# SyncE spreads h of chunk 1 ahead of chunk 3's write; GpSimd makes step 0's low part between two pairs of chunk 3's gathers

## The chip, the cores and the metric

The kernel runs on all 8 cores of one Trainium2 chip. Each core takes 256 of the 2048 samples, and no data passes between cores. The metric is the device time in microseconds of the slowest core. The engines are TensorE (PE, with its weight loads as PEld), VectorE (DVE), ScalarE (ACT), GpSimd (POOL) and SyncE (SP), which here does nothing but wait and issue DMAs.

## The reference

For every sample 32 rows of 32 values are looked up in 32 tables. A compressed interaction network of three layers runs on them, and a small perceptron follows. Cut to what matters:

```python
def _cin(x, Ws, bs):                       # x: (B, 32, 32)
    h = x
    for i, (W, b) in enumerate(zip(Ws, bs)):
        z = jnp.einsum('bhd,bmd,ohm->bod', h, x, W.reshape(O, H, F))
        z = jax.nn.relu(z + b[None, :, None])
        if i < n_layers - 1:
            h, direct = (z[:, :half, :], z[:, half:, :])
        else:
            direct = z
        directs.append(direct)
    return jnp.sum(jnp.concatenate(directs, axis=1), axis=-1)

e = jnp.stack([tbl_0[ids[:, 0]], ...], axis=1)
z = _cin(e, (W0, W1, W2), (b0, b1, b2))
h = jnp.concatenate([z, dense_ctx], axis=1)
h = jnp.maximum(h @ W_top1 + b_top1, 0.0)
h = jnp.maximum(h @ W_top2 + b_top2, 0.0)
y = h @ W_top3
```

## The kernel before

A core works through 16 chunks of 16 samples; a chunk is 32 features by 512 columns (16 samples of 32 values). For each chunk GpSimd gathers the rows with four indirect DMAs (`gather`, L461) into `XG`. SP writes them to DRAM as `x2` (`write_rows`, L346) and loads them back in rotated and repeated layouts: `XE` and `XL` (`load_early`, `load_late`), `xrepS` (`load_xrep`), `XX` (`load_px`) and `XQ` (`load_xq`). VectorE multiplies a rotated tile by a repeated one, and TensorE multiplies the products with the weights.

Layer 0 of a chunk (L0) gives `h`, which ScalarE writes into `hT_rows` (`h_out`, L774 to L777). SP spreads `h` over the partitions by DMA into `hrepS` (`spread_h`, L398, two issues on L402), and ScalarE copies it into PSUM (`hrep`, L768). Layer 1 (L1) multiplies with it. Chunk 0 alone has its `h` spread by TensorE.

The work is cut into steps -1 to 15 of up to ten slots. In step q, slots 0 and 1 are layer 0 of chunk q+1 and slots 2 to 9 are layer 1 of chunk q. Step 0 takes its slots in the order 2, 3, 0, 1, 4, 5, ... 9. `HOW` gives for each slot how it is multiplied: "w" is one pass over fp32 products (L974, four matmuls of about 0.43 us). Every other slot is split: ScalarE rounds the products to `Phi` (L748), some engine forms the rest `Plo` = P - Phi, and TensorE takes two passes over `Phi` (L968, L969) and later one over `Plo` (L984). "g" has GpSimd make `Plo` (L473), "p" and "v" have VectorE make it (L567); the products of "p" lie in PSUM, those of "v" in SBUF.

Step 0 is "wwwwgwpwvw", so it has one "g" slot, slot 4. TensorE's order from there is fixed: the `Phi` passes of slot 4, slot 5, the `Phi` passes of slot 6, the `Plo` pass of slot 4, the `Plo` pass of slot 6, slot 7, slot 8 with its `Plo` pass, slot 9, and then L0 of chunk 2, eight matmuls whose operand is printed as `P,hid` because layer 0's weights lie in the buffer of `hid1`. L0 of chunk 2 begins only when VectorE has made both of its product tiles, from `XE` and from `pz0`, into which ScalarE has copied `xrepS` (`spread_x`, L762). Ahead of that copy in ScalarE's order stands the rounding of `w2` (L889, `W2hi<-hid`), which waits until SP's load of `w2` (L428, printed `hid<-in_w`) has landed.

SP's order at the start: the writes and loads of chunks 0 to 2, `write_rows(3)`, which waits for the last gather of chunk 3, the load of `w2`, `ones`, `W2f`, then the loop, whose first turn issues `spread_h(1)` and `load_xq(1)`. GpSimd's order: gathers of chunks 0 to 2, the low halves of the weights (L480, L486), a wait for `XE` of chunk 2, four gathers of chunk 3, then its loop: `low_part` of slot 4 of step 0, four gathers of chunk 4, and so on.

Of the kernel before, what the change touches and what calls it, by code (L numbers as in the profile page):

```python
# [19 lines left out]
NQ = B // SB  # L20
# [4 lines left out]
GATHERS = SB * F // 128  # L25
# [24 lines left out]
DIRECT_RING = 3  # L50

HEAD_GATHERS = QUAD * GATHERS


AT_HREP1, AT_PXHI, AT_H, AT_Z0_DIRECT, AT_XREP, AT_HREP0 = 1, 1, 6, 7, 8, 9
# [22 lines left out]
class Slot:  # L78

    def __init__(self, entry, how, step, at):  # L80
# [7 lines left out]
STEPS = {q: [Slot(STREAM[at], HOW[q][at], q, at) for at in (FIRST_STEP if q == 0 else range(len(HOW[q])))  # L88
             if HOW[q][at] != "-"] for q in range(-1, NQ)}
# [85 lines left out]
def slot_of(q, kind, at):  # L175
    return next(x for x in SLOTS if (x.q, x.kind, x.at) == (q, kind, at))
# [24 lines left out]
def build(nc, table, ids, dense_ctx, w0_d, w0x_d, w1_d, w2_d, consts_d, ones_d, spread_d, sel_d,  # L201
          W_top1, b_top1, W_top2, b_top2, W_top3, out):
    ctx = ExitStack()
    with ctx:
# [6 lines left out]
        def sem(name):  # L211
            return ctx.enter_context(nc.semaphore(name))
# [76 lines left out]
        early_loaded = [[sem(f"early{u}_loaded{r}") for r in range(EARLY_RING)] for u in range(2)]  # L289
# [33 lines left out]
        def products_at(x):  # L323
            return pP[:, :, :] if x.how == "p" else P[:, x.place % SLOT_RING, :, :]
# [20 lines left out]
        def _(sp):  # L345
            def write_rows(q):  # L346
                c, k = q % QUAD, q // QUAD
                sp.wait_ge(xg_gathered[c], 16 * GATHERS * (k + 1))
                for copy in range(2):
                    to = bass.AP(tensor=x2.tensor, offset=(2 * q + copy) * F * T, ap=[[128, REP], [T, F], [1, 128]])  # L350
                    sp.dma_start(to, XG[:, c, :]).then_inc(x2_head[c], 16)

            def written(q):
                sp.wait_ge(x2_head[q % QUAD], 32 * (q // QUAD + 1))

            def load_early(q, parts=(0, 1)):
                written(q)
                if q >= EARLY_RING:
                    sp.wait_ge(made, slot_of(q - EARLY_RING, "L1", 5).made)
                for u in parts:  # L360
                    of = bass.AP(tensor=x2.tensor, offset=(2 * q * F + 2 * u) * T,
                                 ap=[[T, F], [SHIFT_S * T, REP], [1, 2 * T]])
                    sp.dma_start(XE[:, q % EARLY_RING, 2 * u:2 * u + 2, :], of).then_inc(
                        early_loaded[u][q % EARLY_RING], 16)

            def load_late(q):
                written(q)
                if q >= LATE_RING:
                    sp.wait_ge(made, slot_of(q - LATE_RING, "L1", 9).made)
                of = bass.AP(tensor=x2.tensor, offset=2 * q * F * T + SHIFT_HALF * T,  # L370
                             ap=[[T, F], [SHIFT_S * T, REP], [1, 4 * T]])
                sp.dma_start(XL[:, q % LATE_RING, :, :], of).then_inc(late_loaded[q % LATE_RING], 16)

            def load_xrep(q):
                written(q)
                if q == 2:
                    sp.wait_ge(made, slot_of(1, "L0", 1).made)
                else:
                    sp.wait_ge(xrep_ready, q - 2)
                of = bass.AP(tensor=x2.tensor, offset=2 * q * F * T, ap=[[T, F], [0, REP], [1, T]])  # L380
                sp.dma_start(xrepS[:, :], of).then_inc(xrep_loaded, 16)

            def load_px(q):
                written(q)
                if q == 1:
                    sp.wait_ge(zeroed, 1)
                if q >= 2:
                    sp.wait_ge(px_made, PX_TURN[q - 2] + 1)
                first = px_rows(q).start
                of = bass.AP(tensor=x2.tensor, offset=2 * q * F * T, ap=[[T, PX_LOADED], [SHIFT_HALF * T, 2], [1, T]])  # L390
                sp.dma_start(XX[first:first + PX_LOADED, :, :], of).then_inc(px_loaded[q % 2], 16)
# [32 lines left out]
            load_early(2)  # L424
            load_px(2)
            load_xrep(2)
            write_rows(3)
            sp.dma_start(w2, w2_d).then_inc(w2_loaded, 16)  # L428
            sp.dma_start(ones[:, :], ones_d).then_inc(ones_loaded, 16)
# [2 lines left out]
            for q in range(NQ):  # L432
                if q:
                    load_late(q)
                if q and q + 2 < NQ:
                    load_early(q + 2)
                if q and q + 2 < NQ:
                    load_xrep(q + 2)
                if q and q + 3 < NQ:
                    write_rows(q + 3)  # L440
                if q + 1 < NQ:
                    spread_h(q + 1)
                if q and q + 1 in PX_STEPS:
                    for chunk in PX_STEPS[q + 1]:
                        load_px(chunk)
                if q + 1 < NQ:
                    load_xq(q + 1)
                if q == 1:
                    load_xq(0)
                if 0 <= q - TOP_LOAD_STEP < TOP_LOADS:  # L450
                    load_top(q - TOP_LOAD_STEP)
# [7 lines left out]
        @block.gpsimd  # L459
        def _(pool):  # L460
            def gather(n):  # L461
                q, b = divmod(n, GATHERS)
                c, k = q % QUAD, q // QUAD
                if k >= 1 and b == 0:
                    pool.wait_ge(x2_head[c], 32 * k)
                nc.gpsimd.indirect_dma_start(XG[:, c, D * b:D * b + D], None, table,  # L466
                                             bass.IndirectOffsetOnAxis(ap=idx[:, n:n + 1], axis=0)
                                             ).then_inc(xg_gathered[c], 16)

            def low_part(x):  # L470
                pool.wait_ge(hi_ready, x.part)
                r = (x.part - 1) % PART_RING
                nc.gpsimd.tensor_tensor(Plo[:, r, :, :], products_at(x), Phi[:, r, :, :].bitcast(F32),  # L473
                                        ALU.subtract).then_inc(low_g, 1)

            def w1_low(half):
                pool.wait_ge(w1_loaded[half], 16)
                pool.wait_ge(w1_hi, 2 - half)
                tiles = slice(8 * half, 8 * half + 8)
                nc.gpsimd.tensor_tensor(W1lo[:, tiles, :], W1f[:, tiles, :], W1hi[:, tiles, :].bitcast(F32),  # L480
                                        ALU.subtract).then_inc(w_lo, 1)

            def w0_low():
                pool.wait_ge(w0_sum, 1)
                pool.wait_ge(w_hi, 1)
                nc.gpsimd.tensor_tensor(W0lo[:, :, :], w0a, W0hi[:, :, :].bitcast(F32), ALU.subtract).then_inc(w_lo, 1)  # L486

            for n, rows in enumerate((hT_rows[H:128, :], h1f_rows[H:128, :], W2f[H:128, :],
                                      W0x[:, :, :].bitcast(F32), z2m[:, :, :, :, :])):
                if n:  # L490
                    pool.wait_ge(rows_cleared, n)
                nc.gpsimd.memset(rows, 0.0).then_inc(rows_cleared, 1)

            pool.wait_ge(idx_ready, 1)
            for n in range(HEAD_GATHERS):
                if n == 2 * GATHERS:
                    pool.wait_ge(picked, 4)
                if n == 3 * GATHERS:
                    pool.wait_ge(xlo1_made, 1)
                    w1_low(1)  # L500
                    w0_low()
                    w1_low(0)
                    pool.wait_ge(early_loaded[0][2], 16)
                gather(n)
            pool.wait_ge(idx_ready, 2)
            for q in range(NQ):
                mine = [x for x in STEPS[q] if x.how == "g"]
                due = list(range(GATHERS * (q + QUAD), GATHERS * (q + QUAD + 1))) if q + QUAD < NQ else []
                for at, x in enumerate(mine):
                    if q == 0:  # L510
                        low_part(x)
                    for n in due[at * len(due) // len(mine):(at + 1) * len(due) // len(mine)]:
                        gather(n)
                    if q:
                        low_part(x)

        @block.vector
        def _(dve):
# [93 lines left out]
            def z2_product(k):  # L612
                if k >= 1:
# [10 lines left out]
            dve.wait_ge(idx_loaded, 16)  # L624
            nc.vector.tensor_tensor(ids_t[:, 0:HEAD_GATHERS], ids_t[:, 0:HEAD_GATHERS],
                                    base.broadcast_to([128, HEAD_GATHERS]), ALU.add).then_inc(idx_ready, 1)
            rest = NQ * GATHERS - HEAD_GATHERS
            nc.vector.tensor_tensor(ids_t[:, HEAD_GATHERS:HEAD_GATHERS + rest], ids_t[:, HEAD_GATHERS:HEAD_GATHERS + rest],
                                    base.broadcast_to([128, rest]), ALU.add).then_inc(idx_ready, 1)
# [648 lines left out]
```

## Time and profile before

| what | value |
|---|---|
| time, median of 3 runs | 315.88 us (313.16 to 331.24) |
| the profiled execution's own time | 314.29 us |
| its span on the slowest core (core 6) | 312.5 us |
| spans of the 8 cores | 305.9 to 312.5 us |
| busy on core 6: PE, DVE, POOL, ACT | 95%, 85%, 73%, 61% |
| PE's longest waits on core 6 | 8.2 us at the start, 4.5 us at 38 us |

The profiler's page is of core 6. Starts are counted from the first instruction of the core; the launch adds 1.8 us to the span (314.29 - 312.5). PE is the bound engine: outside of these two stretches it never waits for as much as 1 us. A timeline row has the start, the duration, the engine, the source line and the tiles written and read.

### The profile page before, as it was taken

How to read it: one execution, taken by the hardware profiler on the slowest of the kernel's cores; microseconds unless marked ns; L12 is line 12 of the kernel's file. 1: busy time of each engine (PE TensorE's matmuls, PEld its weight loads, DVE VectorE, ACT ScalarE, POOL GpSimd, SP SyncE). 2: the span in 40 equal slices, each digit the busy share in tenths (PEclk: the TensorE clock that was granted, in tenths of full speed). 3: DMA queues.
4: the chain of work that ended last, by engine and by line, in shares of the span. 5: the costliest groups of instructions: out<-in, count | busy, mean ns of one | idle time of the engine just before them, and what ended most of it. 6: DMA issues, size and time to landing. Idle time of an engine off the chain costs nothing.

```text
span 312.5 us, 3471 instructions; the slowest of 8 cores (305.9 to 312.5 us)
## 1 busy us (share of the span) xinstructions
PE 295.7 (95%) x1027; PEld 188.2 (60%) x1027; DVE 264.8 (85%) x269; ACT 189.2 (61%) x265; POOL 227.7 (73%) x141
## 2 busy tenths in 40 slices
PE   0899859999999999999999999999999999999997
PEld 0664334566666566656665566566666767676766
DVE  6368968969999999399998998899989996978362
ACT  2446425647677667456865675767748787756532
POOL 4747384988798988576987699789887896963500
PEclk9999969999999999999999999999999999999999
DMA  6442737793789776754978295948683847070000
GB/s 176 137 145 62 198 72 245 225 273 126 243 242 222 232 217 212 196 219 75 373 152 312 50 295 156 313 103 267 157 265 131 265 120 220 2 207 5 0 2 0
DMA packets 24823, 54.00 MB, mean 173 GB/s; under 512 B 4771, under 2 KB 10676, under 8 KB 22756
## 3 DMA queue, kind: packets, MB, share of 16 engines
q1 hardware_dynamic: 21812, 50.53, 53.1%
q0 software_dynamic: 2048, 1.05, 2.7%
q10 hardware_dynamic: 944, 2.20, 2.4%
q8 instruction: 8, 0.13, 0.2%
q14 instruction: 11, 0.09, 0.1%
HBM read 43.80 MB, written 2.10 MB: 147 GB/s over the span
## 4 chain that ended last, share of the span: by engine, by line
PE 78%; DMA 7%; POOL 4%; ACT 4%; issue 3%; SPq 2%; DVE 1%; ACTq 0%; DVEq 0%; POOLq 0%
PE pz L974 32%; PE pz L984 12%; PE pz L968 11%; PE pz L969 11%; DMA XX<-x 5%; POOL XG L466 2%; DMA ids_t<-in_ids 2%; DVE pP L583 1%; ACT Phi L748 1%; PE pz L994 1%; SPq L402 1%; PE pV L1020 1%; PE pV L1019 1%; PE pz L1098 1%; DMA XG<-in_table,ids_t 1%
## 5 line engine op out<-in xcount | busy, mean ns | idle before, releaser
L473 POOL TENSOR_TENSOR Plo<-P,Phi 128x1024 fp32r<-128x1024 f32 x65 | 156.7, 2419 | 40.8 <-ACT Phi L748 39.9
L974 PE MATMUL pz<-P,W1f 128*128 128x512 f32 x228 | 108.1, 600 | 0.0
L748 ACT CAST Phi<-P 128x1024 fp32r<-128x1024 f32 x69 | 72.1, 1048 | 38.8 <-DVE P L561 30.0
L466 POOL DMA_INDIRECT XG<-in_table,ids_t x64 | 63.0, 984 | 22.8 <-issue 10.4
L561 DVE TENSOR_TENSOR P<-XE,hrep 128x1024 f32<-128x1024 f32 x61 | 71.6, 1211 | 2.9 <-issue 2.9
L968 PE MATMUL pz<-Phi,W1lo 128*128 128x512 f32 x142 | 69.7, 491 | 1.0 <-ACT Phi L748 1.0
L974 PEld LDWEIGHTS pz<-P,W1f 128*128 128x128 f32 x228 | 43.6, 191 | 35.1 <-issue 30.0
L561 DVE TENSOR_TENSOR P<-XL,hrep 128x1024 f32<-128x1024 f32 x49 | 58.3, 1211 | 0.0
L969 PE MATMUL pz<-Phi,W1hi 128*128 128x512 f32 x142 | 56.2, 395 | 0.0
L984 PE MATMUL pz<-Plo,W1hi 128*128 128x512 f32 x142 | 46.7, 428 | 4.5 <-POOL Plo L473 4.5
L561 DVE TENSOR_TENSOR P<-XE,pz 128x1024 f32<-128x1024 f32 x28 | 32.9, 1218 | 12.8 <-PE pz L984 6.4
L968 PEld LDWEIGHTS pz<-Phi,W1lo 128*128 128x128 f32 x142 | 26.9, 189 | 17.5 <-issue 11.0
L984 PEld LDWEIGHTS pz<-Plo,W1hi 128*128 128x128 f32 x142 | 26.8, 192 | 13.6 <-POOL Plo L473 5.1
L969 PEld LDWEIGHTS pz<-Phi,W1hi 128*128 128x128 f32 x142 | 26.9, 190 | 12.2 <-issue 7.7
L974 PE MATMUL pz<-P,hid 128*128 128x512 f32 x64 | 29.6, 592 | 0.0
L748 ACT CAST Phi<-pP 128x1024 fp32r<-128x1024 f32 x18 | 18.3, 1015 | 12.5 <-DVE pP L561 12.1
L567 DVE TENSOR_TENSOR Plo<-pP,Phi 128x1024 fp32r<-128x1024 f32 x18 | 22.0, 1222 | 2.0 <-ACT Phi L748 1.8
L768 ACT COPY hrep<-hrepS 128x512 f32<-128x512 f32 x30 | 17.7, 588 | 2.3 <-DMA hrepS<-hT_rows 2.3
L974 PEld LDWEIGHTS pz<-P,hid 128*128 128x128 f32 x64 | 12.0, 189 | 11.1 <-issue 9.9
L561 DVE TENSOR_TENSOR pP<-XL,hrep 128x1024 f32<-128x1024 f32 x15 | 18.3, 1220 | 0.0
L583 DVE TENSOR_TENSOR pP<-XX 128x512 f32<-128x512 f32 (+1 forms) x9 | 12.2, 1350 | 5.6 <-DMA XX<-x 5.5
L756 ACT CAST PXhi<-pP 128x512 fp32r<-128x512 f32 (+1 forms) x9 | 5.3, 585 | 17.8 <-DVE pP L583 16.2
(161 smaller groups left out, 306.4 us busy)
## 6 DMA issues: line engine op xcount, KB each, us to landing
XL<-x SPq DMA_DIRECT2D x16, 1024.0 KB
XE<-x SPq DMA_DIRECT2D x28, 512.0 KB
hrepS<-hT_rows SPq DMA_DIRECT2D x30, 256.0 KB
xrepS<-x SPq DMA_DIRECT2D x14, 256.0 KB
XX<-x SPq DMA_DIRECT2D x15, 192.0 KB
x<-XG SPq DMA_DIRECT2D x32, 64.0 KB
W1f<-in_w ACTq DMA_DIRECT2D x2, 512.0 KB, 7.3
XG<-in_table,ids_t POOLq DMA_INDIRECT x64
```

The costliest lines, as they stand in the source:

```text
L466: nc.gpsimd.indirect_dma_start(XG[:, c, D * b:D * b + D], None, table, bass.IndirectOffsetOnAxis(ap=idx[:, n:n + 1], axis=0)).then_inc(xg_ ...
L473: nc.gpsimd.tensor_tensor(Plo[:, r, :, :], products_at(x), Phi[:, r, :, :].bitcast(F32), ALU.subtract).then_inc(low_g, 1)
L561: nc.vector.tensor_tensor(products_at(x), rotated, other.unsqueeze(1).broadcast_to([128, 2, T]), ALU.mult).then_inc(made, 1)
L567: nc.vector.tensor_tensor(Plo[:, r, :, :], products_at(x), Phi[:, r, :, :].bitcast(F32), ALU.subtract).then_inc(low_v, 1)
L583: nc.vector.tensor_tensor(pP[rows, 0, :], XX[rows, 0, :], XX[rows, 1, :], ALU.mult).then_inc(px_made, 1)
L748: nc.scalar.copy(Phi[:, (x.part - 1) % PART_RING, :, :], products_at(x)).then_inc(hi_ready, 1)
L756: nc.scalar.copy(PXhi[rows, :], px_at(step)).then_inc(pxhi_ready, 1)
L768: nc.scalar.copy(hrep[:, half, :], hrepS[:, half, :]).then_inc(hrep_ready, 1)
L968: nc.tensor.matmul(acc, lo_w[:, first + t, :], Phi[:, r, t, :], start=begins and t == 0, stop=False)
L969: nc.tensor.matmul(acc, hi_w[:, first + t, :], Phi[:, r, t, :], start=False, stop=False)
L974: last = nc.tensor.matmul(acc, whole_w[:, first + t, :], whole[:, t, :], start=begins and t == 0, stop=t == 1 and x.kind == "L1" and x is ...
L984: last = nc.tensor.matmul(acc, hi_w[:, first + t, :], Plo[:, r, t, :], start=False, stop=t == 1 and x.kind == "L1" and x is ends(x.q, "L1"))
```

## The change

`low_part` of step 0's "g" slot leaves GpSimd's loop and is put ahead of gather 14, so after the second of chunk 3's four gathers (12 to 15). GpSimd's wait for `XE` of chunk 2 ahead of these gathers is gone. On SP `spread_h(1)` leaves the first turn of the loop and is put ahead of `write_rows(3)`; it still waits for `h` of chunk 1 and for `hrep`. All other work, its amount and its order are as they were.

```diff
+FIRST_LOW_AT = 3 * GATHERS + 2
@@ SyncE
             load_xrep(2)
+            spread_h(1)
             write_rows(3)
             sp.dma_start(w2, w2_d).then_inc(w2_loaded, 16)
@@
-                if q + 1 < NQ:
+                if q and q + 1 < NQ:
                     spread_h(q + 1)
@@ GpSimd
                     w1_low(1)
                     w0_low()
                     w1_low(0)
-                    pool.wait_ge(early_loaded[0][2], 16)
+                if n == FIRST_LOW_AT:
+                    low_part(next(x for x in STEPS[0] if x.how == "g"))
                 gather(n)
@@
                 for at, x in enumerate(mine):
-                    if q == 0:
-                        low_part(x)
                     for n in due[at * len(due) // len(mine):(at + 1) * len(due) // len(mine)]:
```

## Rows read from the trace of the kernel before

**Rows 1.** Spans and mean granted TensorE clock of the cores.
```profile
core 1: 305.9 us, clock 1.000
core 3: 307.9 us, clock 0.994
core 6: 312.5 us, clock 0.989
```

**Rows 2.** Timeline of PE on core 6: start us, us, engine, line, operation, [idle before <-releaser].
```profile
42.87 2.08 PE L984 MATMUL pz<-Plo,W1hi 128*128 128x512 f32 x4 [4.47 <-POOL Plo L473]
...
51.38 3.60 PE L974 MATMUL pz<-P,hid 128*128 128x512 f32 x8
```

**Rows 3.** Timeline of POOL on core 6.
```profile
29.09 2.35 POOL L480 TENSOR_TENSOR W1lo<-W1f,W1hi 128x1024 fp32r<-128x1024 f32 x1 [1.49 <-ACT W1hi L856]
35.74 0.95 POOL L466 DMA_INDIRECT XG<-in_table,ids_t  x1 [4.30 <-DMA XE<-x]
...
39.50 0.94 POOL L466 DMA_INDIRECT XG<-in_table,ids_t  x1 [0.31 <-issue]
40.47 2.35 POOL L473 TENSOR_TENSOR Plo<-P,Phi 128x1024 fp32r<-128x1024 f32 x1
```

**Rows 4.** Stretches of PE on core 6: us, busy, PEclk, DMA share, GB/s.
```profile
38.00:43.00 5.00, 0.53 (x3) 0.86 0.11 20
43.00:50.00 7.00, 7.00 (x15) 0.62 0.52 122
```

**Rows 5.** Timeline of ACT on core 6.
```profile
33.15 1.04 ACT L748 CAST Phi<-P 128x1024 fp32r<-128x1024 f32 x1 [0.49 <-DVE P L561]
...
36.99 0.68 ACT L777 ACTIVATE hT_rows<-pz,consts 64x512 f32<-64x512 f32 x1
...
46.38 0.62 ACT L889 CAST W2hi<-hid 128x512 fp32r<-128x512 f32 x1 [5.11 <-DMA hid<-in_w]
```

**Rows 6.** Timeline of DVE on core 6.
```profile
40.59 3.32 DVE L567 TENSOR_TENSOR Plo<-P,Phi 128x1024 fp32r<-128x1024 f32 x1
47.57 2.35 DVE L561 TENSOR_TENSOR P<-XE,pz 128x1024 f32<-128x1024 f32 x2 [3.67 <-ACT pz L762]
```

**Rows 7.** Timeline of SP's DMA issues on core 6.
```profile
41.93 1.16 SPq L351 DMA_DIRECT2D x<-XG  x2
43.13 0.49 SPq L428 DMA_DIRECT2D hid<-in_w  x1
...
44.80 1.29 SPq L402 DMA_DIRECT2D hrepS<-hT_rows  x2
```

**Rows 8.** Timeline of PE on core 1.
```profile
38.33 1.20 PE L984 MATMUL pz<-Plo,W1hi 128*128 128x512 f32 x4 [1.45 <-POOL Plo L473]
...
44.94 3.67 PE L974 MATMUL pz<-P,hid 128*128 128x512 f32 x8 [0.58 <-issue]
```

**Rows 9.** Timeline of DVE on core 1.
```profile
42.48 2.35 DVE L561 TENSOR_TENSOR P<-XE,pz 128x1024 f32<-128x1024 f32 x2 [2.17 <-ACT pz L762]
```

**Rows 10.** Timeline of PE on core 3.
```profile
39.20 1.43 PE L984 MATMUL pz<-Plo,W1hi 128*128 128x512 f32 x4 [2.28 <-POOL Plo L473]
...
46.88 3.67 PE L974 MATMUL pz<-P,hid 128*128 128x512 f32 x8
```

**Rows 11.** POOL on core 6: last gather of chunk 2, last gather of chunk 4.
```profile
22.93 0.94 POOL L466 DMA_INDIRECT XG<-in_table,ids_t  x1 [0.30 <-issue]
...
47.54 0.95 POOL L466 DMA_INDIRECT XG<-in_table,ids_t  x1 [0.30 <-issue]
```

**Rows 12.** SP on core 6: chunk 2's and chunk 4's write.
```profile
25.93 1.05 SPq L351 DMA_DIRECT2D x<-XG  x2
...
54.58 1.19 SPq L351 DMA_DIRECT2D x<-XG  x2
```

**Rows 13.** DMA issues of the page: out<-in, engine, operation, count, KB each.
```profile
hrepS<-hT_rows SPq DMA_DIRECT2D x30, 256.0 KB
...
XX<-x SPq DMA_DIRECT2D x15, 192.0 KB
```

## The prediction

> **What bounds the kernel now.** I read the spans of the cores first. Core 6 sets the time with 312.5 us, core 1 needs only 305.9 us with the same program, and its granted clock is full [rows 1]. So something costs the slow cores 6.6 us that core 1 doesn't pay. The waits and the timeline of PE on core 6 show where: PE has ended its last Phi pass at 38.40 (42.87 - 4.47) and stands for 4.47 us until GpSimd's Plo of slot 4 is there at 42.8; from 51.38 it works on L0 of chunk 2 [rows 2]. From there on the cores are alike. From the start of L0 of chunk 2 to the end it is 312.5 - 51.38 = 261.1 us on core 6, 305.9 - 44.94 = 261.0 on core 1, and 307.9 - 46.88 = 261.0 on core 3 [rows 1, 2, 8, 10]. PE is busy all that time but for single waits under a microsecond, so the span is the start of this L0 plus 261.0. That start is what I forecast.
>
> Ahead of it, between PE's restart and L0, lies a fixed block: Plo of slots 4 and 6, slot 7, slot 8, slot 9. Core 1 does it in 44.94 - 0.58 - 38.33 = 6.0 us at the full clock [rows 8]. Core 6 needs 51.38 - 42.87 = 8.5 us [rows 2], because the granted clock was 0.86 of full in 38 to 43 and 0.62 in 43 to 50 [rows 4], a mix of the two levels, 2.4 and 1.2 GHz: it fell while PE stood and came back some microseconds into the work. That costs 2.5 us on core 6. On core 3, whose wait was 2.28 us, it costs 46.88 - 39.20 - 6.0 = 1.7 [rows 10]. Core 1, with a wait of 1.45, pays nothing.
>
> Why is Plo late? Phi of slot 4 is ready at 34.19 [rows 5], but GpSimd first waits 4.30 us for XE of chunk 2, then issues four gathers, and only at 40.47 begins the low part [rows 3].
>
> **GpSimd's part.** The last weight half ends at 31.44 [rows 3]. A gather takes 0.95 us and the next follows after 0.31, so gathers 12 and 13 run from about 31.6 to 33.8. The low part then waits for Phi until 34.19 and takes 2.35 us: Plo at 36.6 instead of 42.8, 6.2 earlier. TensorE wants it at 38.40, so this wait is gone, with 1.8 us to spare. Queued behind the low part are gathers 14 and 15: 36.75 to 37.7 and 38.0 to 38.95. The last gather was through at 40.44 [rows 3], so it moves up by 1.5 us, not by the 4.3 of the removed wait, because 2.35 us of low part and the wait for Phi now stand before it.
>
> VectorE's low part of slot 8 takes 3.32 us now, to 43.91, and about 1.1 of it lies behind the end of GpSimd's low part [rows 3, 6]. In the changed kernel GpSimd has none running at 40.6, so it would be done near 41.8. This is no term of the sum: PE comes to it at about 42.1. The Trainium skill (SBUF — State Buffer, 🔬 SBUF: two separate sides) has an exclusive port pair for which a VectorE operation with both inputs in SBUF and a GpSimd operation contend, one blocking the other whole; by that rule, the trace agrees, and a gather of chunk 4 would be the one held back next.
>
> **What is late next.** Without the wait PE would run through its block and stand before L0 of chunk 2 at 38.40 + 6.0 = 44.4. But L0 needs VectorE's two product tiles. On core 6 they begin at 47.57, after a wait of 3.67 us for ScalarE's copy, and end at 49.92 [rows 6]; that copy stands right behind the rounding of w2, which ended at 47.00 after it had waited 5.11 us for its load [rows 5]; the load is issued at 43.13, behind chunk 3's write at 41.93, 1.49 us after the last gather was through [rows 3, 7]. So there is a second chain: last gather, landing, write, load of w2, ScalarE, VectorE. It is 9.5 us from the last gather to the products (49.92 - 40.44), and hidden today by only 1.5 us. Core 1 shows it bare: PE waits 0.58 us for L0, which starts 0.1 after the products end at 44.83 [rows 8, 9]. The change moves this chain up by 1.5 us only.
>
> **SyncE's part.** h of chunk 1 is there at 37.67 [rows 5], so the two issues of the spread (1.29 us in all [rows 7]) run from about 37.75 to 39.05. The last gather lands at 40.4 at the earliest, so in SP's queue they cost nothing; were h later than 39.1, each further microsecond would push the write and w2. ScalarE's copy of hrepS gains too, but stands behind the copy of xrepS, and isn't late. What the spread does cost is traffic: 2 x 256 KB are now under way [rows 13] while gathers 14 and 15 land, where DMA was 11% busy [rows 4]. The trace doesn't show a gather beside the spread alone. The bounds: no delay; or the landing of chunk 4's last gather, through at 48.49 and not written before 54.58, so up to 6.1 us under three large loads, 4.6 more than 1.49 [rows 11, 12]. In between lies chunk 2: through at 23.87, written at 25.93, 2.06 us beside a load of XX, 192 KB, 0.6 more [rows 11 to 13]. The spread is nearer to this than to over 2 MB, but larger; I take 0.8.
>
> The Trainium skill (DMA: Bandwidth & Descriptors, 🔬 Queues, rings and completion order) has each DMA engine take turns between its queues packet by packet, so that the gather's few packets would not stand behind all of the spread; by that rule the delay would be near 0 and the span 0.8 us shorter. The landing under 6.1 us above speaks against it as the whole truth.
>
> **The sum.** Products of L0 ready: 49.92 - 1.49 (last gather earlier) + 0.8 = 49.2; L0 starts at 49.3, where it was 51.4. PE stands from 44.4 to 49.3, 4.9 us, as long as it stands today. The old gap is not closed but moved behind the block. After a stand of 4.47 us the clock cost 2.5, after 2.28 it cost 1.7 [rows 2, 4, 10]; I take 2.5, now paid within L0 and the slots after it. Span: 49.3 + 261.0 + 2.5 = 312.8 us, against 312.5. The same by changes: the wait -4.5, new wait +4.9, clock -2.5 +2.5, and some 0.1 of rounding. Cores like core 1 lose: their XE landed early, so the removed wait was short, and the low part now delays their gathers; they draw near to core 6. With 1.8 us around the span this is 314.6 us. The profiled execution took 314.29; the median of the runs shown, 315.88, is 1.6 above that, which I leave in the range.
>
> **The rivals.** (a) The clock stays up. PE works without a stop from the Phi passes to 44.4, and the new stand doesn't bring the clock down: 49.3 + 261.0 + 1.8 = 312.1 us, with no delay of the gathers 311.3. For it: core 1 and its two short waits. Against it: 2.28 us were enough on core 3. Chance 0.15.
>
> (b) The other side, slower: gathers 14 and 15 land late behind the spread. Each microsecond of delay is one of span. The forecast breaks even with the time before at a delay of 0.5 us; from 1.5 on it is plainly slower; at the upper bound, 4.6, it is 49.92 - 1.49 + 4.6 + 0.1 + 261.0 + 2.5 + 1.8 = 318.4 us. With half of that, 2.3, it is 316.1. For it: that same landing. Against it: 512 KB are a quarter of what was under way then. Chance 0.2.
>
> (c) The change does all it could be read to do: w2 lands early enough, and L0 starts at 44.4 with the clock up: 305.4 + 1.8 = 307.2 us. Against it: the chain from the last gather is 9.5 us long and starts at 38.95 at best. Chance 0.03.
>
> (d) The forecast: the stand moves from slot 4's Plo to L0's products, the clock falls again. Its own range, with a delay of 0 to 1.5 and a clock cost of 1.7 to 2.8, is 313.0 to 315.6 us. Chance 0.62.
>
> **How the numbers follow.** Below 311.0 lie (c) and a little of (a); above 317.5 the far end of (b) and runs that lie as far above the profiled one as the median did, with (b) on top. So 311.0 to 317.5. A measurement of this kernel can tell about 2% from no change, 6.3 us. Only (c) is faster by that, 0.03, with a little for a combination of (a) and a high time before: 0.04. Slower by 6.3 needs 322 us, beyond (b)'s bound: 0.02. Within 2%: 0.94.
>
> **What would show it.** Right, if on the slowest core PE has no wait for Plo of slot 4, but one of 4 to 6 us before L974 with P,hid, released by VectorE's products; if GpSimd's low part starts near 34.2 and the last gather ends near 39.0; if SP's chunk 3 write starts at 40.4 to 42 with the spread before it; if the granted clock is at its lower level after, not before, this L0 has begun; and if L0's start to the end is 263 to 264 us. The spread of the spans should shrink, core 1 rising to about 310. Wrong, if ScalarE's rounding of w2 waits less than 3 us, if the clock stays up, or if the write starts after 42.5.

## The result, and the profile after

The changed kernel takes 338.38 us (median of 4 runs, 337.9 to 340.54); the kernel before had 323.19 us over its 4 runs (313.16 to 331.24). The ratio given for it, 1.0758, 95% interval 1.0553 to 1.0963, holds the runs at 338.06 and 338.69 us against those at 313.16 and 315.88. The forecast was 314.6 us, 311.0 to 317.5, and no change beyond 2%: the time and the verdict are both wrong.

In an execution on all 8 cores some cores may have a lower granted clock for long: all four runs of the changed kernel had such cores, while of the four runs of before only the two at 330.51 and 331.24 us lie at the level that such runs have. The spans by core of the profiled execution of the changed kernel (us, mean granted clock) show both levels side by side:

```profile
core 0: 314.8 us, clock 0.984
core 1: 310.8 us, clock 0.989
core 2: 336.2 us, clock 0.905
core 3: 334.5 us, clock 0.899
core 4: 336.1 us, clock 0.900
core 5: 335.0 us, clock 0.899
core 6: 311.5 us, clock 0.983
core 7: 312.9 us, clock 0.984
```

Four cores stand at 311 to 315 us, four at 334 to 336, with the same program. The stretches of PE on core 2 (us, busy with count, granted clock, DMA share, GB/s) show what the four longer ones have in common:

```profile
56.00:60.00 4.00, 4.00 (x13) 0.84 0.50 134
60.00:100.00 40.00, 40.00 (x112) 0.81 0.69 183
100.00:200.00 100.00, 100.00 (x287) 0.81 0.67 181
200.00:216.00 16.00, 16.00 (x45) 0.81 0.65 191
216.00:224.00 8.00, 8.00 (x30) 0.94 0.74 200
224.00:300.00 76.00, 76.00 (x273) 1.00 0.63 174
```

PE has no wait in it. From 57 to 218 us it works at 0.81 of the full clock, then at the full clock to the end; in 100 to 200 us it makes 287 matmuls where core 0 makes 340. This is a third value beside the two levels of [rows 4]. Cores 3, 4 and 5 have the same stretch at the same time. The page's own times rise with it: L974's 228 matmuls of 600 ns are L975's of 654 ns.

The start, where the change is, on core 0, one of the four that work at the full clock later. PE:

```profile
38.46 1.10 PE L985 MATMUL pz<-Plo,W1hi 128*128 128x512 f32 x4
39.39 1.88 PE L975 MATMUL pz<-P,W1f 128*128 128x512 f32 x4
...
50.30 6.15 PE L975 MATMUL pz<-P,hid 128*128 128x512 f32 x8 [5.75 <-DVE P L562]
```

The 4.47 us wait for Plo of [rows 2] is gone: the Plo pass follows the Phi passes at once. In its place PE stands 5.75 us before L0 of chunk 2; over the eight cores it is 5.5 to 6.8 us. POOL, SP, ACT and DVE on the same core:

```profile
31.80 1.24 POOL L468 DMA_INDIRECT XG<-in_table,ids_t  x1
33.35 0.95 POOL L468 DMA_INDIRECT XG<-in_table,ids_t  x1 [0.30 <-issue]
34.50 2.39 POOL L475 TENSOR_TENSOR Plo<-P,Phi 128x1024 fp32r<-128x1024 f32 x1 [0.20 <-ACT Phi L749]
37.02 0.96 POOL L468 DMA_INDIRECT XG<-in_table,ids_t  x1
38.29 0.95 POOL L468 DMA_INDIRECT XG<-in_table,ids_t  x1 [0.31 <-issue]
```

```profile
37.92 1.25 SPq L403 DMA_DIRECT2D hrepS<-hT_rows  x2
42.13 1.18 SPq L352 DMA_DIRECT2D x<-XG  x2
43.36 0.49 SPq L430 DMA_DIRECT2D hid<-in_w  x1
```

```profile
46.65 0.62 ACT L890 CAST W2hi<-hid 128x512 fp32r<-128x512 f32 x1 [5.16 <-DMA hid<-in_w]
```

```profile
40.81 1.24 DVE L568 TENSOR_TENSOR Plo<-P,Phi 128x1024 fp32r<-128x1024 f32 x1
47.85 2.35 DVE L562 TENSOR_TENSOR P<-XE,pz 128x1024 f32<-128x1024 f32 x2 [5.80 <-ACT pz L763]
```

The last gather is through at 39.24 and chunk 3 is written at 42.13, 2.89 us later, where it was 1.49 [rows 3, 7]; over the eight cores it is 2.86 to 3.20 us, where it was 1.31 to 1.60. SP's queue is empty from 39.17 on, so it is the landing that is late and not the queue. w2 is issued 1.2 us behind the write, ScalarE waits 5.16 us for it, and VectorE 5.80 us for ScalarE. VectorE's low part of slot 8, 3.32 us before [rows 6], takes 1.24. The granted clock on core 0 falls inside the new stand and comes back 5 us into the work:

```profile
46.00:50.00 4.00, 0.00 (x0) 0.81 0.69 157
50.00:54.00 4.00, 3.70 (x5) 0.50 0.97 244
54.00:58.00 4.00, 4.00 (x12) 0.84 0.66 251
```

### The profile page after: what moved, and what is told of

Read it like the earlier page. It is cut to its first block, busy times and chain, and to the rows that moved or that the text cites. A ratio compares the mean times of both kernels' runs of the same rounds, so it can differ in the third digit from the quotient of the medians.

```text
span 336.2 us, 3471 instructions; the slowest of 8 cores (310.8 to 336.2 us)
## 1 busy us (share of the span) xinstructions
PE 319.6 (95%) x1027; PEld 202.5 (60%) x1027; DVE 264.6 (79%) x269; ACT 190.0 (57%) x265; POOL 227.1 (68%) x141
## 4 chain that ended last, share of the span: by engine, by line
PE 84%; issue 6%; POOL 3%; DMA 2%; SPq 2%; DVE 1%; ACT 0%; POOLq 0%; DVEq 0%; ACTq 0%
PE pz L975 38%; PE pz L985 13%; PE pz L969 12%; PE pz L970 12%; POOL XG L468 3%; PE pV L1021 1%; PE pV L1020 1%; PE pz L995 1%; DMA XG<-in_table,ids_t 1%; PE pV L1030 1%; DMA x<-XG 1%; PE pz L1099 1%; DMA hid<-in_w 1%; PE pz L1044 1%; PE pz L1040 1%
## 5 line engine op out<-in xcount | busy, mean ns | idle before, releaser
L975 PE MATMUL pz<-P,W1f 128*128 128x512 f32 x228 | 119.2, 654 | 0.0
L969 PE MATMUL pz<-Phi,W1lo 128*128 128x512 f32 x142 | 75.1, 529 | 0.0
L975 PEld LDWEIGHTS pz<-P,W1f 128*128 128x128 f32 x228 | 47.2, 207 | 38.9 <-issue 34.5
L970 PE MATMUL pz<-Phi,W1hi 128*128 128x512 f32 x142 | 58.8, 414 | 0.0
L985 PE MATMUL pz<-Plo,W1hi 128*128 128x512 f32 x142 | 48.4, 441 | 0.0
L975 PE MATMUL pz<-P,hid 128*128 128x512 f32 x64 | 34.3, 672 | 5.5 <-DVE P L562 5.5
L969 PEld LDWEIGHTS pz<-Phi,W1lo 128*128 128x128 f32 x142 | 28.9, 204 | 16.7 <-issue 11.1
L970 PEld LDWEIGHTS pz<-Phi,W1hi 128*128 128x128 f32 x142 | 29.0, 204 | 14.1 <-issue 9.6
L975 PEld LDWEIGHTS pz<-P,hid 128*128 128x128 f32 x64 | 13.6, 216 | 18.8 <-issue 17.2
L791 ACT ACTIVATE h<-pz,consts 64x512 fp32r<-64x512 f32 x15 | 10.2, 683 | 23.5 <-PE pz L985 18.0
L778 ACT ACTIVATE hT_rows<-pz,consts 64x512 f32<-64x512 f32 x16 | 10.9, 683 | 13.0 <-PE pz L995 12.0
```

What stands on the lines that cost most here:

```text
L778: nc.scalar.activation(hT, pz0[0:H, :], ACT.Relu, bias=b0t[0:H, :]).then_inc(h_made, 1)
L791: nc.scalar.activation(h1[0:H, :], pz1[0:H, q % 2, :], ACT.Relu, bias=b1t[0:H, :]).then_inc(h1_ready, 1)
L969: nc.tensor.matmul(acc, lo_w[:, first + t, :], Phi[:, r, t, :], start=begins and t == 0, stop=False)
L970: nc.tensor.matmul(acc, hi_w[:, first + t, :], Phi[:, r, t, :], start=False, stop=False)
L975: last = nc.tensor.matmul(acc, whole_w[:, first + t, :], whole[:, t, :], start=begins and t == 0, stop=t == 1 and x.kind == "L1" and x is ...
L985: last = nc.tensor.matmul(acc, hi_w[:, first + t, :], Plo[:, r, t, :], start=False, stop=t == 1 and x.kind == "L1" and x is ends(x.q, "L1"))
```

## The experiments

Two questions: is the long stretch at 0.81 the change's doing, and what does the change cost where it is absent? I call a core undisturbed if its mean granted clock over the execution was 0.97 or more, and compare the mean span of such cores over all runs of a session, which no run's slowest pair can move. Sessions A to D ran one after another on chips numbered 14, 9, 9 and 13, so each kernel is held against the kernel before beside it. How far this measure can be trusted: in session B two sets of runs of the kernel before gave 309.4 and 309.2 us; but e3 and e12, one kernel on two chips, differ from the kernel before by 1.5 and by 2.7.

| kernel | session | undisturbed cores | mean span, us | kernel before beside it |
|---|---|---|---|---|
| changed kernel | first | 14 of 32 | 312.6 | |
| e5, changed kernel again | B | 32 of 64 | 312.5 | 309.4 (58 of 136) |
| e11, changed kernel again | D | 20 of 56 | 312.3 | 309.1 (50 of 88) |
| e1, GpSimd's part alone | A | 28 of 32 | 311.2 | 310.1 (50 of 72) |
| e2, SyncE's part alone | A | 46 of 64 | 313.1 | 310.1 |
| e3, change + w2 first | A | 30 of 40 | 308.6 | 310.1 |
| e12, the same as e3 | D | 38 of 64 | 306.4 | 309.1 |
| e4, change + filled stand | A | 22 of 32 | 312.4 | 310.1 |
| e7, change + w2 late | B | 40 of 64 | 318.6 | 309.4 |

In session C (e8 to e10) every core, of the kernel before too, had a mean clock of 0.92 to 0.96, and runs agreed well; there the ratios of the run times stand, and the mean spans are those of all cores.

**e1, GpSimd's part alone.** SyncE as before:

```diff
-            spread_h(1)
             write_rows(3)
@@
-                if q and q + 1 < NQ:
+                if q + 1 < NQ:
                     spread_h(q + 1)
```

> GpSimd's part alone: no wait for XE, the low part between gathers 13 and 14; SyncE as before. What separates the theories: after the change TensorE stood 5.5 to 6.8 us before L0 of chunk 2, and on some cores the granted clock was 0.81 from about 60 to 220 us. Theory A (the stand before L0 of chunk 2, at the entry to the long busy stretch, brings the clock down for long): here the last gather is as early as after the change but without the spread's traffic beside it, so the stand is about 4 us; the long stretch at 0.81 should show in most executions, 330 to 338 us. Rival B (the changed kernel's runs fell on a disturbed chip, the long stretch has nothing to do with the change): as many such executions as of the kernel before beside it, and 313 to 315 us where there is none. Rival C (the spread's traffic is the cause): no long stretch here, 311 to 313 us.

Two of four runs had a pair of cores at the low clock (4 of 32 cores), the kernel before 5 of 9: theory A, that most would have it, isn't borne out, as far as four runs tell, and rival C, that none would, falls. The others took 316.06 and 316.55 us, where before had 315.36 to 316.81; rival B's 313 to 315 was too low. On core 0 the gathers are through at 37.74 and the write follows 1.28 us later, w2 is issued at 40.23:

```profile
39.02 1.16 SPq L352 DMA_DIRECT2D x<-XG  x2
40.23 0.50 SPq L429 DMA_DIRECT2D hid<-in_w  x1
```

PE stands 4.4 to 5.0 us before L0. So GpSimd's part alone moves the stand; it costs 1.1 us on the average core, and nothing that shows on the slowest.

**e2, SyncE's part alone.** GpSimd as before, `spread_h(1)` ahead of `write_rows(3)`:

```diff
+            spread_h(1)
             write_rows(3)
@@
-                if q + 1 < NQ:
+                if q and q + 1 < NQ:
                     spread_h(q + 1)
```

> SyncE's part alone: the spread of h ahead of chunk 3's write; GpSimd as before. The stand for slot 4's Plo stays, 1.5 to 4.8 us, and L0's products come 0 to 2 us later. Theory A: a long stretch at 0.81 as often as before, else 313 to 316 us. Rival B: the same. Rival C (the spread's traffic): the long stretch in most executions, 330 us and more.

Low cores: 18 of 64, where the kernel before had 22 of 72, though spread over 6 of 8 runs against 5 of 9; counted by cores rival C isn't borne out. The ratio of the runs without such cores is 1.0078, 1.0032 to 1.0125; undisturbed cores are 3.0 us longer, and L0's products came later than the 0 to 2 us that I had expected. Core 2 keeps both waits:

```profile
39.38 1.20 PE L985 MATMUL pz<-Plo,W1hi 128*128 128x512 f32 x4 [2.32 <-POOL Plo L474]
...
49.45 6.43 PE L975 MATMUL pz<-P,hid 128*128 128x512 f32 x8 [4.05 <-DVE P L562]
```

Moving the spread alone is the larger loss, 3.0 us against the 1.1 of e1. It puts 2 x 256 KB ahead of w2, which L0 waits for: from w2's issue to ScalarE's rounding it is now 4.1 to 6.0 us over the eight cores, where the kernel before had 2.8 to 3.9.

**e3, the change with w2's load first.**

```diff
             load_xrep(2)
+            sp.dma_start(w2, w2_d).then_inc(w2_loaded, 16)
             spread_h(1)
             write_rows(3)
-            sp.dma_start(w2, w2_d).then_inc(w2_loaded, 16)
```

> The changed kernel with the load of w2 issued ahead of the spread and of chunk 3's write, some 9 us earlier. ScalarE's rounding of w2 then waits for nothing, the copy of xrepS is through near 42.5, VectorE's products of L0 of chunk 2 near 45, and TensorE's stand shrinks from 5.5 to 6.8 us to 0 to 1 us. Spans: L0 starts near 45.0, plus 261.0: 306 us, 308 us with the launch. Theory A: no long stretch at 0.81 or rarely, 307 to 309 us, faster than both. Rival B: long stretches as often as in the kernel before beside it, with times near 330 there. Rival D (the long stretch comes from the dense work after 60 us, whatever stands ahead): as often as after the change.

PE stands only 0.6 us before L0 on every core; core 0:

```profile
45.48 3.67 PE L975 MATMUL pz<-P,hid 128*128 128x512 f32 x8 [0.61 <-DVE P L562]
```

Yet there were low cores in 4 of 5 runs (10 of 40 cores): theory A falls again. Undisturbed cores are 1.5 us shorter than those of before, 2.6 us longer than the 306 I expected (e12, below, comes to 306.4); PE now meets ScalarE's Phi of step 1 too early, with single waits of 1.4 to 2.4 us, on core 7:

```profile
68.76 0.47 PE L969 MATMUL pz<-Phi,W1lo 128*128 128x512 f32 x1 [2.38 <-ACT Phi L749]
```

**e4, the change with the stand filled.** `FILL` = 20 matmuls whose results are not used, ahead of L0 of chunk 2; cut to the call:

```diff
+                if part == "high" and x is opens(2, "L0"):
+                    fill_stand(FILL)
```

> The changed kernel with 20 more matmuls of 128x512 that TensorE makes while it would stand before L0 of chunk 2 (their results are not used). At the full clock they take 20 x 0.233 = 4.7 us of the stand of 5.5 to 6.8 us, so L0 starts when it did, near 49 to 51. Theory A: the clock stays up, no long stretch, spans 310 to 312, 312 to 314 us. Rival B: long stretches as often as in the kernel before. Rival D: as after the change, 338 us; more work even makes it likelier.

Low cores in 3 of 4 runs; the filled stand doesn't keep the long stretch away either. On core 1 the fill keeps the full clock:

```profile
42.36 5.12 PE L1139 MATMUL pz<-W1hi 128*128 128x512 f32 x20
48.88 3.67 PE L976 MATMUL pz<-P,hid 128*128 128x512 f32 x8 [1.40 <-DVE P L563]
```

Its eight matmuls take 3.67 us, where core 1 of the changed kernel took 5.78, and from L0 to the end it needs 309.9 - 48.88 = 261.0 us, the figure of before. The mean did not fall (312.4), since on three cores L0 started at 51.7 to 52.9; on core 0 w2 took 4.9 us from its issue to ScalarE's rounding. Why it landed so late there is open.

**e5 and e6, the changed kernel and the kernel before again.** No edit.

> The changed kernel once more, in more executions and beside the kernel before on one chip. So far all four of its executions had the long stretch at 0.81 on at least one pair of neighbouring cores (18 of 32 cores), the kernel before in 5 of 9 (22 of 72 cores). Theory A (the change brings the stretch on): again nearly every execution, about half of the cores, 336 to 340 us. Rival B (the stretch comes whatever the kernel): about a third of the cores as in the kernel before beside it, and executions without it at 316 to 318 us, where the kernel before has 315 to 317.

> The kernel before, unchanged, profiled in this place. Both theories: 315 to 317 us where no core has the stretch at 0.81, 330 to 336 where one pair has it. Theory A: about a third of the cores have it; Rival B: as many as with the changed kernel beside it. If a disturbed execution is profiled, its trace shows where the stretch begins: A puts it right behind TensorE's restart, B anywhere.

Medians of 337.76 us (8 runs) against 334.46 (17 runs of before beside it): 1.010. Every run of either kernel had low cores: 32 of 64 with the change, 78 of 136 before it. In e6 they were 58 of 96. Rival B holds here: the stretch comes without the change. Stretches of PE in e6's core 4, the kernel before, which has one:

```profile
20.00:24.00 4.00, 4.00 (x14) 0.93 0.68 247
24.00:28.00 4.00, 4.00 (x11) 0.81 0.27 81
...
46.00:50.00 4.00, 4.00 (x10) 0.68 0.90 177
50.00:100.00 50.00, 50.00 (x136) 0.81 0.66 199
100.00:180.00 80.00, 80.00 (x229) 0.81 0.63 184
180.00:188.00 8.00, 8.00 (x28) 0.93 0.78 260
188.00:300.00 112.00, 112.00 (x399) 1.00 0.61 184
```

and in e5's core 2, the changed kernel:

```profile
100.00:200.00 100.00, 100.00 (x343) 1.00 0.82 215
200.00:208.00 8.00, 8.00 (x26) 0.90 0.58 172
208.00:300.00 92.00, 92.00 (x291) 0.81 0.54 142
```

It begins at about 23 us in one, ahead of any place that the change touches, and at about 204 us, long after every stand, in the other. Cores 0 and 1 of the same execution of e6 enter it at about 54 us, so the place where the changed kernel's cores 2 to 5 enter it is not the change's own either.

**e7, w2 later still.** w2's load after XL of chunk 1:

```diff
                 if q:
                     load_late(q)
+                if q == 1:
+                    sp.dma_start(w2, w2_d).then_inc(w2_loaded, 16)
```

> The changed kernel with the load of w2 issued after XL of chunk 1 instead of ahead of ones: some 3 us later and behind 1 MB of traffic, so TensorE's stand before L0 of chunk 2 grows from 5.5 to 6.8 us to 10 to 14 us. Undisturbed: 4 to 8 us more than the changed kernel, 320 to 325 us. Theory A: the stretch at 0.81 on more than half of the cores, in every execution, 342 us and more. Rival B: as rarely as in the kernel before beside it, about a third of the cores.

PE stands 11.3 to 14.8 us over the eight cores; core 7:

```profile
54.77 6.30 PE L976 MATMUL pz<-P,hid 128*128 128x512 f32 x8 [11.27 <-DVE P L563]
```

```profile
51.12 0.62 ACT L891 CAST W2hi<-hid 128x512 fp32r<-128x512 f32 x1 [10.68 <-DMA hid<-in_w]
```

On average the stand is 12.5 us, 6.2 more than in e5, and undisturbed cores take 318.6 us, 6.1 more than in e5: the chain through w2 sets the time, microsecond for microsecond. Low cores: 24 of 64, fewer than before (78 of 136), with more than twice the stand.

**e8, w2 first in the kernel before; e9, with GpSimd's part; e10, the spread behind the write.** On SyncE e8 and e9 move only w2's load up behind `load_xrep(2)`; e10 is the changed kernel with

```diff
-            spread_h(1)
             write_rows(3)
+            spread_h(1)
             sp.dma_start(w2, w2_d).then_inc(w2_loaded, 16)
```

> The kernel before with one edit: the load of w2 is issued right behind xrepS of chunk 2, ahead of chunk 3's write. If the chain last gather, write, w2, ScalarE, VectorE is what L0 of chunk 2 waits for once slot 4's Plo is early, then here, where Plo stays late, it gives little: the stand for Plo remains (1.5 to 4.8 us), the wait of 0.6 to 0.9 us before L0 on the fast cores goes. Undisturbed cores: 0 to 1 us shorter on average than with the kernel before beside it. Rival: w2's load shares the engines with XE of chunk 2 and delays it and with it the gathers: 1 to 2 us longer.

> GpSimd's part of the change and the early load of w2, with the spread of h where it was before. Both ends of the stand are then gone: slot 4's Plo is ready near 36, L0's products near 45. Undisturbed cores: L0 near 44.5 to 46; then the spread, issued behind chunk 3's write at about 41 and landing 3.5 us later, is the next to be late, as slot 2 of step 1 needs it near 48. If it is not late, 306 to 308 us on an average core; if it is, 308 to 310. Rival (the spread's place was the useful half of the change): 2 us or more longer than the kernel with all three edits, whose undisturbed cores had a mean of 308.6.

> The changed kernel with the spread of h just behind chunk 3's write instead of ahead of it, still ahead of w2's load. If the spread's traffic is what made the last gathers of chunk 3 land 2.9 us after the last was through, instead of 1.3 to 1.5, then here it is 1.5 us again, w2 is issued 1.3 us after the end of the write's issues, so at the same time as after the change or a little earlier, and L0 starts within 0.5 us of where it did: means of 311.5 to 313 on undisturbed cores. Rival (the gathers land late because of what the wait for XE had kept apart, not the spread): still 2.9 us from the last gather to the write, and L0 1.3 us later, 313.5 and more.

e8: 0.999 (0.9958 to 1.0022). With Plo late, the early w2 is worth nothing that shows in the run times, 0.7 us on the average core (321.9 against 322.6), as expected. e9: 0.9951 (0.9921 to 0.9981), and 321.0 us on the average core. The two together are worth 1.6 us there, about what e3 gains with the spread moved as well (1.5; e12 gains 2.7); whether the spread's new place adds anything is not shown, as e3 did not run beside e9. In e9 the spread is next, as its second case had it; PE and ACT on core 0:

```profile
43.39 3.67 PE L974 MATMUL pz<-P,hid 128*128 128x512 f32 x8 [0.61 <-DVE P L561]
47.91 0.49 PE L994 MATMUL pz<-PXc,W0x 128*128 128x512 f32 x1 [0.84 <-DVE PXc L594]
50.34 0.50 PE L968 MATMUL pz<-Phi,W1lo 128*128 128x512 f32 x1 [1.95 <-ACT Phi L748]
```

```profile
45.16 0.59 ACT L768 COPY hrep<-hrepS 128x512 f32<-128x512 f32 x1 [4.31 <-DMA hrepS<-hT_rows]
```

e10: 1.0144 (1.0079 to 1.0209), 328.0 us on the average core. The last gather of chunk 3 is through at 36.46 + 0.95 = 37.41 and the write is at 38.82, 1.41 us later, instead of 2.89 (1.41 to 1.68 over the eight cores):

```profile
36.46 0.95 POOL L468 DMA_INDIRECT XG<-in_table,ids_t  x1 [0.30 <-issue]
```

```profile
38.82 1.16 SPq L352 DMA_DIRECT2D x<-XG  x2
40.08 2.47 SPq L403 DMA_DIRECT2D hrepS<-hT_rows  x2
42.59 0.60 SPq L430 DMA_DIRECT2D hid<-in_w  x1
```

```profile
50.22 5.56 PE L975 MATMUL pz<-P,hid 128*128 128x512 f32 x8 [7.50 <-DVE P L562]
```

So it is the spread's traffic that holds the gathers. But the rest of the expectation missed, L0's start within 0.5 us of where it was. On core 0 the two issues of the spread now take 2.47 us, and w2 starts at 42.59 behind them; over the eight cores it takes 4.0 to 6.1 us from w2's issue to its rounding, where the changed kernel has 2.9 to 4.4, and PE stands 7.3 to 8.7 us. What the gathers gain, w2 loses with the spread right ahead of it, and more: cores take 5.4 us more than before, where the change cost 3.1 us in session B. The change itself did not run beside e10.

**e11 and e12, the change and the best version on one chip.** No new edit.

> The changed kernel a third time, to get its ratio on a chip where runs agree. Forecast from the undisturbed cores of the other sessions (mean 312.5 against 309.6 of the kernel before): 1.007 to 1.012 times the kernel before beside it. Rival, that the change itself costs what the first comparison gave: 1.05 and more.

> The changed kernel with the load of w2 ahead of the spread and of the write, again, beside the changed kernel on one chip. TensorE's stand before L0 of chunk 2 is 0.6 us instead of 5.5 to 6.8. From the undisturbed cores so far (308.6 against 309.6 before and 312.5 after): 0.995 to 0.998 times the kernel before, and 1.2% below the changed kernel. Rival (the stand costs nothing, as other work limits the cores): as the changed kernel.

Medians: before 331.5 us (11 runs), changed kernel 334.58 (7 runs), 1.009; change with w2 first 328.65 (8 runs), 0.991, better than the 0.995 to 0.998 that I expected. Undisturbed cores: 309.1, 312.3 and 306.4 us. The rival for e11, that the change itself costs 5% or more, falls. Low cores were 36 of 56 with the change, 26 of 64 with w2 first, 38 of 88 before.

## Why the prediction was wrong

**The level.** The step that failed is the last sentence of "The sum": "the median of the runs shown, 315.88, is 1.6 above that, which I leave in the range". One of the three runs shown was at 331.24, and I left it out with no reason. The kernel before takes 329 us and more in 17 of 17 runs beside e5 and in 10 of 11 beside e11, when a pair of cores works at 0.81 of its clock for about 160 us. That costs some 20 us: beside e5 the cores of the kernel before took 309.4 us on average where undisturbed and 330.0 where not. So undisturbed and disturbed cores of the same kernel lie further apart than this change moves either. A range for the time had to hold both levels. There is a third: of all cores in sessions A, B and D 26 had a mean clock of 0.85 or less and spans of 344 to 361 us, six of them with the kernel before, and 9 runs took 349 to 363 us. None of these was profiled. Over e5 and e11 and the first four runs, 86 of 152 cores of the changed kernel had the stretch, and 116 of 224 of the kernel before beside e5 and e11. On one chip the change had it less often, on the other more often; that it raises the chance a little is not excluded, and what brings the stretch on stays open. The Trainium skill (TensorE: Matmul & The Clock Gate, Seeing it yourself) describes a peak-current limiter that takes a die to 13/16 of the clock when three of its cores run dense matmuls, and holds it while the load lasts. The 0.81 agrees; but here it took pairs of cores, two of each die in the profiled execution, and let them go at 218 us in the midst of the same load.

**The first ratio.** 1.0758 compares runs at the lower level with runs of before at the upper one. Like with like it is 1.010 and 1.009 in the two repeats, medians without an interval of their own, and +3.1 to +3.2 us on undisturbed cores. The change is slower by 1%, within the 2% that I forecast, on the side of rival (b), and more than the 0.3 us that the sum gave for the slowest core.

**The stand moves, it is not closed.** Right in kind. Plo is ready before PE wants it, L0's products take over, released by ScalarE's copy behind w2. Forecast 4.9 us, measured 5.5 to 6.8. e3 undoes it, with 0.6, and e7 doubles it, so the chain through w2 is shown.

**SyncE's part.** Right that its queue costs nothing, wrong in the size of its traffic. The landing of the last gather: I took 0.8 us of delay, between 0 and 4.6; it is 2.89 - 1.49 = 1.4 on core 0, and e10 gives the 1.41 us landing back. The nearest row, 0.6 beside 192 KB, was too small a load. With 1.4 in the sum the forecast would have been 315.2 us, 0.9 above the time before and not 0.3. What I drew from the arbitration that the Trainium skill describes (DMA: Bandwidth & Descriptors, 🔬 Queues, rings and completion order), a delay near 0, is not borne out here.

**GpSimd's part.** Low part at 34.50, last gather through at 39.24; forecast 34.2 and 39.0. The first gather, right behind the low half of the weights, takes 1.24 us, not 0.95, a few tenths that I missed. VectorE's low part of slot 8 is done at 42.05, near the 41.8 forecast, but no gather of chunk 4 is held back by it, as the prediction had it: in the changed kernel they take 0.94 to 0.96 us beside it on all eight cores, where on core 6 before one took 1.77.

**L0's start.** 49.3 was forecast; undisturbed cores in the profile have 48.8 to 50.9. On core 0 it is 50.3: 0.6 from the landing, the rest from the later gathers and w2.

**The clock after the stand.** 2.5 us was forecast on top of 261.0, and 263 to 264 us in all. The 261.0 stood on cores 1, 3 and 6 alone; over the eight cores of the kernel before it was 260.2 to 263.6. From L0 to the end core 0 needs 314.8 - 50.30 = 264.5, core 1 (L0 at 48.95) 261.9, core 6 (48.78) 262.7, core 7 (50.91) 262.0: 3.5, 0.9, 1.7 and 1.0, none of them within 263 to 264. That it is the clock, core 1 of e4 shows with its 261.0. On three of the four it is less than 2.5. One reason shows on core 1: before, PE was idle for 0.5 us of 60 to 80 us, and now it is busy throughout, so part of the slow start is won back from waits.

**The spread of the cores.** Core 1 rose from 305.9 to 310.8, "about 310" was forecast. That the fast cores lose was right, and it is where most of the 1% comes from. In the two profiles L0 of chunk 2 starts at 44.9 to 51.9 us before and at 48.8 to 50.9 after, on average 1.8 us later (0.9 between e6 and e5): early Plo wins the latest cores 1 us, and the chain through the delayed gathers costs the earliest 4. The rest of the 3.1 us lies behind L0's start, where the clock is paid now: from there to the end it is 262.8 us on average on the four undisturbed cores, and was 261.1. On the slowest undisturbed core the forecast of 312.8 stands against 314.8.

## What to carry to other kernels

When a wait is removed, follow the other inputs of the next instruction back to their issue: here a 256 KB weight load, in a queue behind a wait for gathers, became the bound, and issuing it some 11 us earlier turned a loss of 0.9% into a gain of 0.9%. A bulk transfer moved up isn't free because its queue is idle: it delayed the landing of small gathers by 1.4 us, and they released the chain. And look at every run of before, not at the median: where a kernel has two levels 20 us apart, the range must hold both, and core by core comparison is what shows an effect of 1%.

## What the hardware showed that I had not expected

A stretch of granted clock 0.81 that lasts about 160 us, always on two neighbouring cores (0 and 1, 2 and 3, and so on) or several such pairs, seen to begin at 23, at 54 to 57 and at 204 us, and on core 2 of the changed kernel to begin and to end while PE was never idle; in session A it touched 22 of 72 cores of the kernel before, in session B 78 of 136. Neither a stand of 0.6 us (e3) nor one of 11 us and more (e7) changed that in a way that the runs can tell. And an issue on SP can slow down when there is traffic ahead of it: the spread's two issues took 1.25 us on core 0 of the changed kernel and 2.47 in e10, though only 1.25 to 1.82 on the other cores of e10.
